# Softmax probabilities as scaled f16 from the exponential, turned by DMA, in a two-layer gated attention kernel

**Trace summary.** The page is one execution under the profiler, slowest core; times in us unless marked ns, Lnnn a source line. Parts: engine busy times, 40 slices in busy tenths (PEclk is TensorE's granted clock), DMA queues, the critical chain, the costliest instruction groups (busy, mean ns, idle before and its releaser), DMA issues.

```text
span 841.6 us, 16677 instructions
## 1 busy us (share of the span) xinstructions
PE 605.9 (72%) x6057; PEld 441.7 (52%) x6115; DVE 612.6 (73%) x1239; ACT 504.2 (60%) x838; POOL 385.7 (46%) x535
## 2 busy tenths in 40 slices
PE   0884586786777876886876977665129998989944
PEld 0443333545545545554554555444128887878833
DVE  4586637767887787878778667763668998989923
ACT  0334225587677677776786787896017766766700
POOL 4000406446366365365364344554024767677640
PEclk9995687898998998989987989796559999999975
DMA  6100001000000000000000000000136889889732
GB/s 227 70 1 0 1 2 63 1 2 1 1 9 0 0 6 0 0 6 0 0 7 1 2 8 1 8 1 7 41 117 220 228 240 249 245 213 250 184 41 100
DMA packets 41244, 53.68 MB, mean 64 GB/s; under 512 B 3914, under 2 KB 33057, under 8 KB 41185
## 3 DMA queue, kind: packets, MB, share of 16 engines
q1 hardware_dynamic: 32353, 40.84, 14.6%
q0 software_dynamic: 8832, 12.06, 7.9%
HBM read 43.46 MB, written 9.44 MB: 63 GB/s over the span
## 4 chain that ended last, share of the span: by engine, by line
PE 28%; DVE 23%; ACT 12%; issue 12%; POOL 9%; DMA 8%; DVEq 5%; SPq 1%; POOLq 1%; ACTq 0%
ACT ex_flat L1221 5%; DMA ysum<-stage,scratch 4%; POOL ysum L664 4%; ACT pT L1216 3%; PE tbank L826 3%; DVE nmx L1522 3%; DVEq L1909 3%; PE slot L693 2%; PE mbank L787 2%; PE tbank L779 2%; PE tbank L745 2%; PE tbank L748 2%; DVE msb L1455 2%; POOL qm_flat L572 2%; PE slot L815 2%
## 5 line engine op out<-in xcount | busy, mean ns | idle before, releaser
L1522 DVE TENSOR_REDUCE nmx<-slot 128x1 f32<-128x1024 f32 x128 | 156.1, 1220 | 46.7 <-PE slot L815 45.5
L1221 ACT ACTIVATE ex_flat<-slot,nb,qsc 128x1024 f32<-128x1024 f32 x128 | 154.7, 1209 | 17.3 <-POOL nb L599 16.3
L1216 ACT ACTIVATE pT<-tbank 128x1024 bf16<-128x1024 f16 x120 | 123.3, 1027 | 58.9 <-PE tbank L826 58.2
L580 POOL TENSOR_SCALAR p16f<-ex_flat 128x1024 f16<-128x1024 f32 x128 | 134.9, 1054 | 14.0 <-ACT ex_flat L1221 3.1
L599 POOL TENSOR_TENSOR nb<-nmx,qsc 128x1 f32<-128x1 f32 x128 | 25.8, 202 | 174.5 <-DVE nmx L1522 138.2
L664 POOL DMA_INDIRECT ysum<-stage,scratch x46 | 80.1, 1741 | 46.4 <-DMA ysum<-stage,scratch 19.3
L826 PE MATMUL tbank<-identh,p16f 128*128 128x128 f16 x1024 | 90.2, 239 | 14.9 <-ACT pT L1216 12.9
L826 PEld LDWEIGHTS tbank<-identh,p16f 128*128 128x128 f16 x1024 | 73.6, 108 | 36.3 <-issue 17.5
L815 PE MATMUL slot<-kT_flat,qT 128*128 128x512 bf16 x198 | 70.9, 418 | 21.7 <-ACT ex_flat L1221 13.7
L564 POOL TENSOR_TENSOR rstd<-ve,neg_half 128x1 f32<-128x1 f32 x32 | 17.6, 550 | 138.8 <-DVE ve L1421 118.4
L1323 ACT ACTIVATE stage<-obank 128x1024 f16<-128x1024 f16 x23 | 23.5, 1023 | 61.5 <-PE obank L1076 61.5
(11 more groups left out here) (353 smaller groups left out, 1581.0 us busy)
## 6 DMA issues: line engine op xcount, KB each, us to landing
scratch<-in_L_ffn_w_dram SPq DMA_DIRECT2D x46, 640.0 KB, 4.8
cs_flat<-in_ctx_dram SPq DMA_DIRECT2D x1, 1024.0 KB, 5.8
xs<-in_x_dram SPq DMA_DIRECT2D x1, 1024.0 KB, 8.3
ysum<-scratch SPq DMA_DIRECT2D x1, 1024.0 KB, 4.5
xrows<-xr SPq DMA_DIRECT2D x8, 128.0 KB, 1.7
cs_flat<-ysum SPq DMA_DIRECT2D x2, 512.0 KB, 4.3
out_dram<-qm_flat SPq DMA_DIRECT2D x8, 128.0 KB, 1.8
stage<-in_L_ffn_gate_w_dram SPq DMA_DIRECT2D x1, 768.0 KB, 7.9
```

What stands on the lines that cost most here:

```text
L580: nc.gpsimd.tensor_scalar(p16[:, h % NP, :], ex[:, h % NE, :], 255.0, OFF16, ALU.mult, ALU.add).then_inc(p_rounded, 1)
L1216: fn(pT[:, h % 2, :, :].rearrange("p c t -> p (c t)"), pbank[:, :].bitcast(F16), ACT.Copy, bias=-OFF16).then_inc(pT_by_act, 1)
L1221: fn(ex[:, s % NE, :], slot[s % 2][:, :], ACT.Exp, scale=qsc[:, s:s + 1], bias=nb[:, s:s + 1], accum_out=sm[:, s:s + 1]).then_inc(exp_read ...
L1522: nc.vector.tensor_reduce(nmx[:, s:s + 1], slot[s % 2][:, :], op=ALU.max, axis=AX.X, negate=True).then_inc(negmax_ready, 1)
```

**Old kernel.**

| what | before |
|---|---|
| time, median of 3 | 846.04 us |
| profiled execution, its own time | 843.48 us |
| its span | 841.6 us |
| TensorE busy | 605.9 us (72%) |
| VectorE busy | 612.6 us (73%) |
| ScalarE busy | 504.2 us (60%) |
| GpSimd busy | 385.7 us (46%) |
| granted TensorE clock, mean | 0.864 of full speed |

**Reference program.**

```python
def _fq_unsigned(x, axis):
    s = jnp.max(x, axis=axis, keepdims=True) / 255.0
    s = jnp.maximum(s, 1e-08)
    q = jnp.clip(jnp.round(x / s), 0.0, 255.0) * s
    return x + jax.lax.stop_gradient(q - x)
...
attn = jnp.einsum('bhqd,bhkd->bhqk', q, k)
attn = jax.nn.softmax(attn.astype(jnp.float32), axis=-1)
attn = _fq_unsigned(attn, axis=-1)
out = jnp.einsum('bhqk,bhkd->bhqd', attn, v)
...
x = x + jnp.tanh(g_xattn[0]) * _L0_xattn_ref(_layernorm(x, axis=-1), ctx_2048, ctx_2048, L0_xattn_gamma)
x = x + jnp.tanh(g_ffn[0]) * _L0_ffn_ref(_layernorm(x, axis=-1), L0_ffn_gate_w, ...)
x = x + jnp.tanh(g_xattn[1]) * _L1_xattn_ref(_layernorm(x, axis=-1), ctx_2048, L1_xattn_Wq, ...)
x = x + jnp.tanh(g_ffn[1]) * _L1_ffn_ref(_layernorm(x, axis=-1), L1_ffn_Wr, ...)
```

**Modification.** The exponential's bias gets the logarithm of 255 times 2^-24 added, and its output is f16: 2^-24 is f16's lowest step, so the conversion rounds to the 255 steps and GpSimd's rounding is left out. The probabilities go from SBUF to SBUF by one transposing DMA a head, from SyncE's queue, with four buffers; TensorE's transposes and the copies out of PSUM are left out. The PSUM bank that they used makes a ring of two with `xbank`. The integer values are held as f16, and the scale 1/255 leaves the output scale, since the sums carry it.

```diff
+STEP16 = 2.0 ** -24
+LN_P = math.log(255.0 * STEP16)
...
-        vint = sb("vint", [P, NB, D], BF16)
+        vint = sb("vint", [P, NB, D], F16)
...
-        pT = sb("pT", [P, 2, NB, P], BF16)
+        pT = view(scratch, 8192, [P, NP, NB, P], F16)
...
-        pbank, xbank = tbank
+        xring = [tbank[1], tbank[0]]
+
+        def xbank(kind, u):
+            return xring[{"ffn": u, "smax": FU + u, "sexp": FU + NU + u, "z": FU + 2 * NU}[kind] % 2]
...
-            for t in range(NB):
+            def turn_probs(b, h, first):
+                sp.wait_ge(exp_ready, H * b + h + 1)
+                if h >= NP or not first:
+                    sp.wait_ge(pv_done, H * b + h - NP + 1)
+                sp.dma_start(pT[:, h % NP, :, :], p16[:, h % NP, :], transpose=True).then_inc(p_turned[h % NP], 16)
+
+            def store_rows(t):
...
+            for b in range(NB):
+                for h in range(H):
+                    turn_probs(b, h, b == 0)
+                if b >= 1:
+                    store_rows(b - 1)
+            store_rows(NB - 1)
...
-            def round_probs(b, h):
-                pool.wait_ge(exp_ready, H * b + h + 1)
-
-                pool.sem_inc(pool_waited, 1)
-
-                nc.gpsimd.tensor_scalar(p16[:, h % NP, :], ex[:, h % NE, :], 255.0, OFF16,
-                                        ALU.mult, ALU.add).then_inc(p_rounded, 1)
-
...
-                    nc.gpsimd.tensor_tensor(nb[:, s:s + 1], nmx[:, s:s + 1], qsc[:, s:s + 1],
-                                            ALU.mult).then_inc(bias_ready, 1)
-                    if s >= 1:
-                        round_probs(b, s - 1)
-                    elif not first:
-                        round_probs(b - 1, H - 1)
+                    pool.sem_inc(pool_waited, 1)
+                    nc.gpsimd.tensor_scalar(nb[:, s:s + 1], nmx[:, s:s + 1], qsc[:, s:s + 1], LN_P,
+                                            ALU.mult, ALU.add).then_inc(bias_ready, 1)
...
-                bank = banks[u % len(banks)]
-                if u >= len(banks):
-                    pe.wait_ge(max_ready, NU * n + u + 1 - len(banks))
-                elif len(banks) == 1:
-                    pe.wait_ge(ffn_read, FU * n)
+                bank = banks[u % len(banks)] if banks else xbank("smax", u)
+                ring = len(banks) if banks else 2
+                if u >= ring:
+                    pe.wait_ge(max_ready, NU * n + u + 1 - ring)
+                elif banks is None:
+                    pe.wait_ge(ffn_read, FU * n - 1 + u)
...
-                elif bank is xbank:
-                    pe.wait_ge(ffn_read, FU * n + u)
+                elif bank is None and u >= 2:
+                    pe.wait_ge(ffn_read, FU * n + u - 1)
+                if bank is None:
+                    bank = xbank("ffn", u)
...
-                pe.wait_ge(*moved(b, h))
+                pe.wait_ge(p_turned[h % NP], turns(b, h) + 16)
...
-                for c in range(NB):
-                    last = nc.tensor.transpose(pb16[:, c, :], p16[:, h % NP, c * P:(c + 1) * P], identh[:, :])
-                last.then_inc(p_turned, 1)
...
-                fn(pT[:, h % 2, :, :].rearrange("p c t -> p (c t)"), pbank[:, :].bitcast(F16), ACT.Copy,
-                   bias=-OFF16).then_inc(pT_by_act, 1)
-
             def exp_c(b, s):
+                if s >= NP or not isinstance(b, int) or b > 0:
+                    act.wait_ge(p_turned[s % NP], turns(b, s))
                 act.wait_ge(bias_ready, H * b + s + 1)
-                fn(ex[:, s % NE, :], slot[s % 2][:, :], ACT.Exp, scale=qsc[:, s:s + 1],
+                fn(p16[:, s % NP, :], slot[s % 2][:, :], ACT.Exp, scale=qsc[:, s:s + 1],
                    bias=nb[:, s:s + 1], accum_out=sm[:, s:s + 1]).then_inc(exp_ready, 1)
...
-            ts(vout[:, :], vsc[:, :], UP / 255.0, None, ALU.mult)
+            ts(vout[:, :], vsc[:, :], UP, None, ALU.mult)
```

More of the change, by code:

```diff
@@ L1 @@
+import math
 from contextlib import ExitStack
@@ L20 @@
 HUP = 64.0
-OFF16 = 1024.0
+STEP16 = 2.0 ** -24
+LN_P = math.log(255.0 * STEP16)
 EPS = 1e-5
@@ L200, in flamingo_gated_two_layers @@
         rsm = sb("rsm", [P, H])
-        NE = 2
         NP = 4
         ex_flat = sb("ex_flat", [P, IT * T // 2])
-        ex = view(ex_flat, 0, [P, NE, T])
         p16f = sb("p16f", [P, NP * T // 2])
         p16 = view(p16f, 0, [P, NP, T], F16)
-        pT = sb("pT", [P, 2, NB, P], BF16)
+        pT = view(scratch, 8192, [P, NP, NB, P], F16)
         on = sb("on", [P, D])
@@ L368, in flamingo_gated_two_layers @@
         exp_ready = sem("exp_ready")
[L369 to L372, removed]
+        p_turned = [sem(f"p_turned{i}") for i in range(NP)]
         pv_done = sem("pv_done")
@@ L421, in flamingo_gated_two_layers @@
         act_waited = sem("act_waited")
-        BY_DVE = (6,)
         NU = 2 * NJ
@@ L441, in unit, with turns @@
             return (kind, k) if (kind == "ffn" and has_b or kind in ("smax", "sexp") and has_a) else (None, 0)
[L443 to L448, removed]
+        def turns(b, h):
+            return 16 * (H // NP * b + h // NP)
         mb16 = mbank[:, :].bitcast(BF16).rearrange("p (c t) -> p c t", t=P)
@@ L460, in flamingo_gated_two_layers @@
         NPIECE = 4
-        pb16 = pbank[:, :].bitcast(F16).rearrange("p (c t) -> p c t", t=P)
         sb16 = [t[:, :].bitcast(BF16).rearrange("p (n c t) -> p n c t", n=2, t=P) for t in slot]
@@ L645, in _ @@
             body(NB - 1, False, False, False, False)
-            round_probs(NB - 1, H - 1)
             root(NB - 1, 3)
@@ L709, in turn_ctx, with scores_max @@
                 turn(csb, ctx_turned)
-            def scores_max(n, u, banks=(xbank,)):
+            def scores_max(n, u, banks=None):
                 pe.wait_ge(q_high_masked, HA * n + u + 1)
-                bank = banks[u % len(banks)]
-                if u >= len(banks):
-                    pe.wait_ge(max_ready, NU * n + u + 1 - len(banks))
-                elif len(banks) == 1:
-                    pe.wait_ge(ffn_read, FU * n)
+                bank = banks[u % len(banks)] if banks else xbank("smax", u)
[4 more added lines that the diff above has]
+                    pe.wait_ge(ffn_read, FU * n - 1 + u)
                 for t in range(2):
@@ L730, in turn_max, with scores_exp @@
                 last.then_inc(max_turned, 1)
-            def scores_exp(n, u, banks=(xbank,)):
+            def scores_exp(n, u, banks=None):
                 j, par = u // 2, u % 2
                 pe.wait_ge(q_low_masked, HA * n + u + 1)
-                bank = banks[u % len(banks)]
+                bank = banks[u % len(banks)] if banks else xbank("sexp", u)
+                ring = len(banks) if banks else 2
                 if u == 0:
                     pe.wait_ge(mT_ready, n + 1)
-                if u >= len(banks):
-                    pe.wait_ge(pA_ready, NU * n + u + 1 - len(banks))
+                if u >= ring:
+                    pe.wait_ge(pA_ready, NU * n + u + 1 - ring)
                 r = slice(32 * j, 32 * j + 32)
@@ L751, in columns_a @@
             def columns_a(n, what):
-                bank = mbank if what else xbank
+                bank = mbank if what else xbank("z", 0)
                 if what == 0:
@@ L766, in turn_x, with ffn_up @@
                 turn(xn[k], turned[kind])
-            def ffn_up(n, u, bank=xbank):
+            def ffn_up(n, u, bank=None):
                 if u == 0:
                     pe.wait_ge(low_ready["ffn"], n + 1)
-                elif bank is xbank:
-                    pe.wait_ge(ffn_read, FU * n + u)
+                elif bank is None and u >= 2:
+                    pe.wait_ge(ffn_read, FU * n + u - 1)
+                if bank is None:
+                    bank = xbank("ffn", u)
                 for w, base in ((wg, 0), (wu, 256)):
@@ L833, in values_c @@
                 for c in range(NB):
-                    last = mm(obank[:, h * HD:(h + 1) * HD], pT[:, h % 2, c, :],
-                              vint[:, c, h * HD:(h + 1) * HD], start=(c == 0), stop=(c == NB - 1))
+                    dst = obank[:, h * HD:(h + 1) * HD]
+                    val = vint[:, c, h * HD:(h + 1) * HD]
+                    last = mm(dst, pT[:, h % NP, c, :], val, start=(c == 0), stop=(c == NB - 1))
                 last.then_inc(pv_done, 1)
@@ L913, in body @@
                     extra(b, *unit(EARLY, s, has_a, has_b))
[L914 to L917, removed]
                     if s >= 4:
@@ L987, in _ @@
             pe.wait_ge(v_rounded, 1)
+            pe.wait_ge(z_read, 1)
             for c in range(KC):
-                if c == 1:
-                    pe.wait_ge(z_read, 1)
                 for i in range(NB):
@@ L1028, in _ @@
             L = NB - 1
[L1029 to L1032, removed]
+            for h in range(H - 4, H):
+                values_c(L, h, False)
             turn_out(L)
@@ L1177, in negate_max, with exp_a, tanh_gate @@
```

(22 more changed lines are left out.)

**Effect.** Run time went down by 4.6%.

The changed kernel takes 806.62 us (median of 4 runs, 806.26 to 807.81) against 845.84 us before: a ratio of 0.9543, 95% interval 0.9515 to 0.9571, so 39.2 us faster. The forecast was 796 us, 750 to 860, faster.

What follows compares the result with a forecast made beforehand. No engine was full in most of the attention loop; VectorE was then to set the pace. About 38 us from six full tiles and 12 us from the last two made 50 us, so 796 us, range 750 to 860.

Steps and rivals of the forecast that it cites:

- its largest term: Attention loop, six full tiles: half of VectorE's idle share goes, 10% of some 365 us, about 38 us.
- 0.68 us of transposes per head: Attention loop, TensorE: each head loses eight transposes of 233 ns in pipelined records, 55.5 / 82 = 0.68 us.
- VectorE sets the pace, and half of its idle time goes: Attention loop: VectorE, idle 11.3 of 55 us, becomes the pacing engine; half that idle going saves about 38 us.
- nearly everything: Attention loop, VectorE: it keeps its 1220 ns maximum per head and nearly all its other work.
- The six full tiles: Attention loop, some 365 us: half of VectorE's idle share going is 10%, about 38 us saved.
- units could alternate: Cross-attention and feed-forward units: the second PSUM bank lets them alternate; no size of its own.
- ScalarE's relief: Last two tiles, ScalarE full at 29.41 of 30 us: losing a 1.03 us copy per head saves some 0.4 us.
- The last two tiles: End of the attention loop, 32 heads: some 0.4 us saved on each, about 12 us, then two score slots limit.
- its latency is hidden: Transposing transfer, 256 KB per head: its result is wanted three steps after the exponential, about 10 us, so latency is hidden.
- The way to the other side: Transposing transfers hold their queue 4.2 us each, setting the loop at 540 us, not 447; 940 us in all; slower, chance 0.22.

**Why the forecast came true, and what in it did not.**

The forecast was 796 us, some 50 us faster, within 750 to 860; the kernel took 806.6 us, 39.2 us faster. The direction and the range were right, the account behind them in part only. That the sum came within 11 us is luck in part: its largest term rested on a step that failed, and two effects for which it had no term, the second bank and the clock, pulled against each other.

**Main cause.** The gain is the PSUM bank that the transposes gave up, together with the rounding that left GpSimd, less what TensorE's clock takes back. The turns by DMA (which also end the copies out of PSUM) are worth little by themselves: with one bank they lose 14.7 us on top of the moved rounding (828.3 to 842.9 us), and save 10.1 us where the clock is held up. They make the second bank possible. With the whole change but one bank in place of two the kernel took 842.9 us, 3.3 us less than before; the second bank brings it from there to 806.6 us, by 36.3. With the rounding alone moved into the exponential, and turns, copies and the one bank as before, it took 828.3 us, 18.0 us less. In the table, idle transposes are eight of a constant per head on TensorE, into an unused half of a PSUM bank, which nothing waits for or reads; differences between rows are good to about 2 us.

| step, one after the other | us | granted clock, 170 to 450 us |
|---|---|---|
| kernel before | 846.2 | 0.92 |
| rounding in the exponential, alone | 828.3 | 0.95 |
| turns by DMA too, copies gone, idle transposes kept on TensorE, one bank | 818.2 | 0.95 |
| the second bank too, idle transposes kept | 796.6 | 0.96 |
| the idle transposes taken out: the changed kernel | 806.6 | 0.79 |

**What ate the rest: the clock.** The forecast counted 0.68 us of transposes per head as time that TensorE loses, and left its other work as it was. Eight transposes of a constant per head, put back into the changed kernel with nothing that waits for them, made it 10.0 us faster (796.6 us) and raised the granted clock from 0.79 to 0.96 in the loop. Without them TensorE has more gaps (busy 218.64 of 280 us, with them 228.79) and is at 1.2 GHz for a larger part of the time: a score matmul took 463 ns and with them 382 ns. TensorE's busy time per head fell from 214.67 / 75 = 2.86 us to 218.64 / 81 = 2.70 us only, by 0.16 and not by 0.68; 38 of the 150 score matmuls in the stretch before left no record in the trace, and the 4.6 us of unexplained idle time there would add 0.06. With one bank the same transposes save 24.8 us (842.9 to 818.2 us), probably because each slower matmul also keeps the one bank longer, which no run isolates. The Trainium skill says on the page "TensorE: Matmul & The Clock Gate", under "What's actually happening", that "the default state is throttled, and activity releases the throttle". The trace agrees in direction: 2,698 matmuls in 280 us went with 0.96, and 1,985 with 0.79.

**"VectorE sets the pace, and half of its idle time goes": this step failed.** From 170 to 450 us VectorE was idle 280 - 216.51 = 63.5 us before and 280 - 215.39 = 64.6 us after; its idle share has not moved. It got through more heads because each costs it less: 216.51 / 75 = 2.89 us before, 215.39 / 81 = 2.66 us after. The forecast had VectorE keep "nearly everything", but several of its SBUF instructions had been lengthened by GpSimd's rounding beside them: a 128x768 cast to f16 took 1305 ns and takes 548 with the rounding gone, a 128x256 copy 749 and 282. In the kernel before, the six casts that began 0.15 us into a rounding ended some 0.4 us after its end, and the one in the loop that met none took 0.55 us; a two-input subtraction that follows each cast and stayed at 1.07 us did not run beside a rounding there. The Trainium skill states, on the page "SBUF — State Buffer" under "SBUF: two separate sides", that VectorE and GpSimd share a port pair as an exclusive lock for some kinds of VectorE instruction: whichever starts first keeps it for its whole instruction and the other is blocked. The trace agrees, in that these casts end only after the rounding, while score maxima, which read PSUM, took 1.23 us when they began inside a rounding and 1.22 us otherwise; no run isolates the port itself.

That the pace is not VectorE's alone was shown by one more reduction of 0.68 us per head: it cost 0.32 us per head (847.7 us), about half of the some 0.61 us that it takes in VectorE's queue; the rest went into idle time, which fell from 64.6 to 40.8 us of 280. The pace is a chain over engines, scores, maximum, bias, exponential and the units between them in program order. Followed back in the changed kernel's trace from 170 to 450 us, some 35% of it is TensorE and 34% VectorE, so TensorE at its lower clock is as large a part of it as VectorE. The six full tiles, forecast to give 38 us, gave 29.7 (362.4 to 332.7 us from the first head's maximum to the 97th's).

**The second bank was named, and not sized.** The forecast said that units could alternate and gave this no term of its own. It was the largest: 36.3 us as the change stands, 21.6 us at the higher clock. With one bank TensorE waited 21.0 us of 280 for VectorE to read the unit before it and 11.2 us for ScalarE; with two it waited 8.2 us for VectorE, and the wait for ScalarE is gone from the rows.

**ScalarE's copies.** The forecast gave ScalarE's relief a price only in the last two tiles, where it was full. A copy of 128x1024 put back per head, waiting for nothing, cost 21.9 us (828.5 us), 0.18 us of 1.07 each. So ScalarE's queue counts in part, not only in the last tiles.

**The last two tiles: mis-sized.** Twelve microseconds were forecast, 0.4 us a head. From the maximum of the 97th head to that of the 128th it took 576.4 - 495.0 = 81.4 us before and 540.9 - 465.1 = 75.8 us after: 5.6 us, not 12. In the last tile alone the 16 heads from the copy of their score scales to the last maximum took 576.4 - 543.0 = 33.4 us before and 540.9 - 509.2 = 31.7 us after, 0.1 us a head. Much of the rest went to the clock: from 500 to 520 us the changed kernel is at 0.50, the lower level throughout, and with the idle transposes put back the last tile took 530.3 - 501.5 = 28.8 us, 0.3 us a head less than before, and the two tiles 71.5 us, 9.9 less.

**The transfer.** That its latency is hidden held. A transposing transfer lands 3.1 us after its issue (3.0 to 4.8), about one head's 3.46 us, and in 128 heads matmuls waited for it three times, 5.1 us in all. The way to the other side, 4.2 us of queue per transfer, for which the forecast had no row, did not come about: by the page's packet times a transfer keeps the sixteen transfer engines for some 1.43 us, and in the last tile one came every 31.7 / 16 = 1.98 us.

**What to carry to other kernels.**

Before moving work off TensorE, look at the granted clock of that stretch and ask what it will be with the gaps: work taken away can lengthen all that stays, and an instruction count or a busy share alone does not show it. Ask of a change that moves data elsewhere what buffer it frees; here the freed PSUM bank was worth more than the engine time. When a GpSimd pass runs beside VectorE all the time, compare VectorE's equal instructions with and without it in the trace before counting VectorE's time as given.

**What the chip showed that was not expected.**

Idle matmuls made the kernel faster: 796.6 against 806.6 us, with the granted clock 0.96 against 0.79.

The transposing transfer uses the transfer engines more than its bytes suggest. The hardware queue's lines of the page, queue, packets, MB and share of 16 engines' span, of the changed kernel:

```profile
q1 hardware_dynamic: 167521, 74.41, 38.0%
```

Before, the same queue had 32,353 packets, 40.84 MB and 14.6%. The 128 transposes thus add 135,168 packets of 33.57 MB / 135,168 = 248 bytes, and (0.380 x 804.7 - 0.146 x 841.6) / 128 = 1.43 us of all sixteen engines each: 262,144 bytes in 1.43 us, some 183 GB/s while busy. The Trainium skill expects 350 to 400 GB/s of a transposing transfer (page "Advanced Engine Details and Errata", under "X-Bar Transpose (TRN2)"). The trace does not agree for these 256 KB transfers between SBUF tensors; by this estimate the queue could take one every 1.43 us, while one came every 3.46 us, and every 1.98 us in the last tile.
